# Moving the zeroing of the scatter rows in a fused perceiver layer

**Profile.** One profiled execution on the slowest core, in us unless ns is written; L12 is line 12 of the kernel. 1 busy time (PEld: TensorE's weight loads), 2 busy tenths in 40 slices (PEclk: granted clock), 3 DMA queues, 4 the chain that ended last, 5 costly groups with the idle time before them and its releaser, 6 DMA issues.

```text
span 1467.4 us, 24647 instructions
## 1 busy us (share of the span) xinstructions
PE 1382.4 (94%) x8042; PEld 879.9 (60%) x8043; DVE 781.0 (53%) x1871; ACT 586.5 (40%) x1082; POOL 156.8 (11%) x200
## 2 busy tenths in 40 slices
PE   6879999999999999999996899999999999999997
PEld 5658677686676876768764544444444444444442
DVE  5665876868777777787665532222222222232225
ACT  3565665756747567466670211212112121121100
POOL 1001012020020200302003100000000000000005
PEclk9999999999999999999999999999999999999997
DMA  9793142341322412325028807524325166100005
GB/s 363 269 351 144 52 154 92 116 161 50 134 102 104 182 50 109 127 79 209 29 91 329 320 28 279 217 83 158 135 105 196 44 256 249 44 21 21 14 15 172
DMA packets 53568, 207.52 MB, mean 141 GB/s; under 512 B 4902, under 2 KB 5012, under 8 KB 47388
## 3 DMA queue, kind: packets, MB, share of 16 engines
q1 hardware_dynamic: 40320, 123.14, 22.7%
q0 software_dynamic: 13184, 83.89, 14.9%
q10 hardware_dynamic: 28, 0.01, 0.0%
HBM read 144.11 MB, written 62.91 MB: 141 GB/s over the span
## 4 chain that ended last, share of the span: by engine, by line
PE 80%; DVE 8%; ACT 4%; issue 4%; POOL 2%; DMA 1%; SPq 0%; DVEq 0%; ACTq 0%; POOLq 0%
PE bank L624 22%; PE bank L1466 8%; PE bank L1424 7%; PE bank L606 6%; PE bank L608 5%; PE bank L607 5%; PE bank L1387 4%; PE bank L1492 4%; PE bank L1408 3%; PE bank L616 3%; PE bank L1433 2%; PE bank L1448 2%; PE bank L1514 2%; ACT moe_w L954 2%; DVE moe_w L1115 2%
## 5 line engine op out<-in xcount | busy, mean ns | idle before, releaser
L624 PE MATMUL bank<-moe_w,arena 128*128 x736 | 330.9, 592 | 0.0
L492 DVE SCALAR_TENSOR_TENSOR arena<-bank,now_scales,arena 128x512 f32<-128x512 f32 x92 | 69.1, 751 | 344.0 <-PE bank L608 344.0
L624 PEld LDWEIGHTS bank<-moe_w,arena 128*128 128x128 f32 x736 | 132.7, 190 | 132.5 <-issue 132.5
L1424 PE MATMUL bank<-moe_w 128*128 128x257 f32 x768 | 189.8, 385 | 6.5 <-DVE moe_w L886 6.5
L429 ACT ACTIVATE arena<-arena 128x512 f32<-128x512 f32 x92 | 58.3, 633 | 335.7 <-DVE arena L492 335.7
L1424 PEld LDWEIGHTS bank<-moe_w 128*128 128x128 f32 x768 | 138.2, 192 | 25.6 <-DVE moe_w L886 5.8
L606 PE MATMUL bank<-moe_w,arena 128*128 x368 | 139.7, 379 | 1.3 <-POOL pool_mark L384 1.3
L607 PE MATMUL bank<-moe_w,arena 128*128 x368 | 139.5, 379 | 0.0
L608 PE MATMUL bank<-moe_w,arena 128*128 x368 | 139.5, 379 | 0.0
L1466 PE MATMUL bank<-moe_w 128*128 128x512 f16 x384 | 114.4, 379 | 10.0 <-ACT moe_w L943 7.0
L929 ACT ACTIVATE moe_w<-bank,cols,ugain 128x512 f32<-128x512 f32 x96 | 74.6, 777 | 61.6 <-PE bank L1467 60.8
(11 more groups left out here) (234 smaller groups left out, 2158.4 us busy)
## 6 DMA issues: line engine op xcount, KB each, us to landing
moe_w<-w_halves POOLq DMA_DIRECT2D x8, 4096.0 KB, 13.2
moe_w<-in_L_ffn_w_dram POOLq DMA_DIRECT2D x8, 4096.0 KB, 24.4
w_halves<-moe_w SPq DMA_DIRECT2D x48, 512.0 KB, 3.1
xs_rows<-blocks SPq DMA_DIRECT2D x8, 2048.0 KB, 14.8
moe_w<-in_L_ffn_w_dram SPq DMA_DIRECT2D x16, 1024.0 KB, 6.3
arena<-in_ctx_dram SPq DMA_DIRECT2D x32, 384.0 KB
arena<-in_L_ffn_w_dram SPq DMA_DIRECT2D x8, 1024.0 KB, 4.8
blocks<-in_L_ffn_w_dram SPq DMA_DIRECT2D x8, 1024.0 KB, 4.8
```

The lines of the kernel that those rows point to most:

```text
L492: nc.vector.scalar_tensor_tensor(out=h_sb[:, fb % 2, :], in0=bank[fb % 2][:, :], scalar=now_scales[:, KD:KD + 1], in1=b1_rows[:, bass.ds(s ...
L624: last = nc.tensor.matmul(Y[:, :], hT_sb[:, fb % 2, c, :], moe_flat[:, bass.ds((e % 2) * 16384 + 8192 + (4 * fb + c) * DIM, DIM)], start=( ...
L1424: last = nc.tensor.matmul(bank[h][:, 0:KEYS], qkT[:, c, b, h * P:(h + 1) * P], cnT[:, b % 2, c, :], start=(c == 0), stop=(c == KC - 1))
```

**Timings so far.**

- median of three runs: 1471.23 us (1470.09 to 1471.26)
- the profiled execution: 1469.05 us, span 1467.4 us
- PE busy: 1382.4 us, 94%
- DVE busy: 781.0 us, 53%
- ACT busy: 586.5 us, 40%
- POOL busy: 156.8 us, 11%
- queue q1 (SyncE's), share of 16 DMA engines: 22.7%, 123.14 MB
- period of a middle group: 93 us

**Computes.**

```python
x = x + xattn(layernorm(x), ctx_768, ...)   # 16 heads of 64, context layer norm, softmax over 257 keys
x = x + attn(layernorm(x), W_qkv, W_o)      # 16 heads of 32, over the 32 tokens of a batch
x = x + moe(layernorm(x), ...)
# moe:
logits = (x @ gate_w + gate_b) / 0.9
topk_vals, topk_idx = top_k(logits, 2)      # softmax over the two
h = gelu(x @ w1[e] + b1[e]); y_e = h @ w2[e] + b2[e]
out = layernorm(sum of gate_prob * y_e)
```

**Change tried.** Before, SyncE writes three of the nine pieces of zeros ahead of the first group, and six within it, behind its first two context loads; the third raw load of the first group, which overwrites blocks, waits for all of them, and so do GpSimd and VectorE before the second group. Now all nine are issued behind the first group's part of the queue, once GpSimd has cleared blocks for the first time; VectorE waits for them before it first writes into blocks in a group, and GpSimd before a scatter.

```diff
-            def group(g, nxt, zero):
+            def group(g, nxt):
...
                         if later:
                             sp.wait_ge(b_full, B_FILLS * (g - 1) + PV_AT + 1)
                         else:
-                            sp.wait_ge(xs_zeroed, 16 * (EXPERTS + 1))
+                            sp.wait_ge(zeros_ok, 1)
                         raw_load(g, 2)
...
                     if nxt:
                         ctx_load(sp, g + 1, b)
-                    for e in zero[3 * b:3 * b + 3]:
-                        zero_rows(e)
...
-            sp.wait_ge(zeros_ok, 1)
-            for e in range(ZERO_FIRST):
-                zero_rows(e)
             sp.wait_ge(setup_full, 8)
             raw_load(0, 0)
-            group(0, True, range(ZERO_FIRST, EXPERTS + 1))
+            group(0, True)
+            sp.wait_ge(blocks_zero, 1)
+            for e in range(EXPERTS + 1):
+                zero_rows(e)
             with sp.Fori(1, GROUPS - 1) as g:
-                group(g, True, ())
-            group(GROUPS - 1, False, ())
+                group(g, True)
+            group(GROUPS - 1, False)
...
             def scatter(g):
                 pool.wait_ge(slots_ready, g + 1)
+                pool.wait_ge(xs_zeroed, 16 * (EXPERTS + 1))
...
             body(0, True, False, True)
-            pool.wait_ge(xs_zeroed, 16 * (EXPERTS + 1))
             body(1, True, True, True)
...
             def ss_turn(g, q):
                 if q == 0:
                     dve.wait_ge(blocks_zero, g + 1)
+                    dve.wait_ge(xs_zeroed, 16 * (EXPERTS + 1))
...
             dve.wait_ge(consts, 7)
-            dve.wait_ge(xs_zeroed, 16 * (EXPERTS + 1))
             with dve.Fori(1, GROUPS - 1) as g:
```

More of the change, by code:

```diff
@@ L53 @@
 LAST_AT = (0, 32, 64)
-ZERO_FIRST = 3
 FB = FF // 512
```

**After the run.** The kernel now needs 0.56% more time.

The changed kernel takes 1478.22 us (median of five, 1475.95 to 1482.14) where the kernel before takes 1471.23 us (1469.38 to 1471.26): a ratio of 1.0056, 95% interval 1.0038 to 1.0074, so slower by 0.4% to 0.7%. The profiled execution, at 1482.14 us, is the slowest of its five; its span is 1480.5 us.

What follows compares the result with a forecast made beforehand. TensorE, busy for 94% of the span, was taken to set the time. 9.5 us won at the first hole and 12 us lost at the second gave +2.5 us, 1474 us, range 1465 to 1480.

Steps and rivals of the forecast that it cites:

- First hole: First group: VectorE waits 6.09 us for a context load queued behind zeros, TensorE then idles 5.86 us; forecast to go.
- The worth of that: Before the second group: about 9.5 us come back, 3.5 us of them from the low 1.2 GHz clock after the wait.
- Second hole: Third group's first batch: its context load, issued after the zeros on the same queue, makes VectorE, then TensorE wait.
- Its length: Wait for the third group's context load: about 10 us on VectorE, 8.5 us on TensorE, zeros ending near 180 us.
- Low clock after the new hole: After TensorE's wait for the third group's context: a low clock as before, costing 3.5 us more.
- The wait for all zeros before the first write into blocks: In ss_turn: comes later than the wait for the third group's context and ends inside it, so no added cost.
- The moved wait in the scatter: GpSimd's wait for the zeros, moved to before a scatter: costs nothing.

**Why the prediction held, and which of its terms were off.**

The forecast was slower by 2.5 us, 1474 us, range 1465 to 1480; measured 1478.22 us, slower by 7.0 us. The main cause of the measured outcome: the 17.0 MB of zeros, moved to the start of the second group, keep SyncE busy issuing for 40.12 us, the third group's context load behind them arrives at 181.36 us, and TensorE stands still for 15.40 us for work that needs it. With half of the zeros left out and all else as in the changed kernel, the kernel took 1459.63 us, 18.8 us less than the changed kernel beside it; with all zeros written, but three of the nine pieces at their early place, it took 1462.17 us.

That the median lies inside the range is in part luck. With the terms as the traces have them the same sum is 1471.23 - 6.3 + 17.8 = 1482.7 us, above the range.

- First hole, forecast to close: right. VectorE's 6.09 us wait for a context load in the first group is gone, and TensorE's wait after it fell from 5.86 to 0.77 us. With the zeros out of that place, and no second hole, the kernel is faster than before (1459.63 us with half of the zeros, 1462.17 us with three pieces early and six late, 1463.31 us with all of them late, on GpSimd's queue and read from another tile, against about 1470 us).
- The worth of that, forecast 9.5 us: mis-sized. In the traces it is 6.3 us. The idle time gave back 5.1 us, and the low clock behind it only 1.2 us of the forecast 3.5 us: the 32 matmuls of the first group's output projection took 10.02 us, then 8.83 us. TensorE still waited 0.77 and 1.53 us there and was busy for 1.47 of the 3 us from 105 to 108 us, and the clock fell once more, to 0.50 in the window from 108 to 111 us. In two of the other versions it stayed at 1.00 and the same matmuls took 7.14 us.
- Second hole at the context load of the third group's first batch, with norm_probs and the transposes behind it: right in its place and its chain, line for line.
- Its length, forecast 10 us on VectorE and 8.5 us on TensorE: mis-sized, 16.66 and 15.40 us, and this is the largest miss. The sum had the zeros' 17.0 MB at the rate of the kernel before as 42 to 45 us from 137 us on in the old time; at 374 GB/s they are 45.6 us already, which is 12 us of wait. The rate held (376 GB/s), but from the first issue of the zeros to the arrival of the context passed 50.2 us (131.12 to 181.36): the last halves store ahead of the zeros, 1.0 MB, and the context itself, 0.4 MB, had to go through too, and 18.5 MB at 376 GB/s are 49 us. The work that TensorE had in hand, 1.3 us, was close to the 1.5 us of the forecast.
- Low clock after the new hole, forecast 3.5 us: it is there, and costs 2.4 us (7.59 us in place of 5.22 us for the same instructions).
- The wait for all zeros before the first write into blocks, forecast to end inside the hole: right, the write at 193.10 us shows no wait, but as a second gate it was nearly as large. With the zeros on GpSimd's queue the context came in time (a wait of 0.56 us) and this wait took 12.61 us, TensorE's 13.00 us: 1475.95 us. With the zeros read from another tile too, so that neither wait stands, all 17.0 MB go beside the second group's work and the kernel takes 1463.31 us; in its trace at most 0.7 us are left that the traffic could cost.
- The moved wait in the scatter, forecast to cost nothing: right; the first scatter comes at 230.66 us, 49 us after the context load that stood behind the zeros.

So 6.3 us won and 17.8 us lost in the traces, 11.4 us in all, where the forecast had 9.5 and 12. That the medians differ by 7.0 us and not by 11.4 us is explained in part at most. The time around the change, from the first group's first context load to the third group's, repeats within 0.3 us in two traces of each kernel. But the traces are of executions about 2 us below the median of the kernel before, and 3.9 and 1.4 us above that of the changed kernel; what differs in an execution at the median, no trace shows.

**What to carry to other kernels.**

Bulk writes that nothing was waiting for had two prices here: what stands behind them in the same queue, and what reuses the memory that they are read from. Before moving one, divide the bytes (with all that is ahead of and behind it in the queue) by the rate that the trace shows, and lay that length over the next load that an engine needs and the next write to the source tile. Here the 17.0 MB, with what went through the queue ahead of them and the load behind, needed 50 us, the next need came after 33.6 us, and splitting it into a piece of 6.3 MB in an idle place and one of 10.7 MB after it was enough.

**What the runs showed of the hardware.**

With much ahead in its queue, SyncE was held up in issuing. It took 40.12 us to issue nine writes of 17.0 MB, and 0.81 us for two stores of 1.0 MB just before; GpSimd, on its own queue, issued the same nine in 7.89 us:

```profile
132.12 7.89 POOL L787 DMA_DIRECT2D xs_rows<-blocks  x9
```

That is a line of the timeline of the kernel with the zeros on GpSimd's queue; its DMA view from 134 to 184 us has the two queues (packets, MB, share of the 16 engines), GpSimd's first:

```profile
q0 software_dynamic: 4279, 16.95, 90.1%
q1 hardware_dynamic: 444, 1.84, 9.2%
```

From its issue to VectorE's start the context load took about the same in both, 9.7 us (171.68 to 181.36) and 9.3 us (153.03 to 162.36); what the other queue won is that it could be issued 17.0 us sooner, counted from the first group's first context load.

The Trainium skill's page DMA: Bandwidth & Descriptors, section Issuing engines are not separate DMA queues, says that transfers issued by scalar, sync or gpsimd run on the same 16 DMA engines and interleave. By that the context load passes among the zeros while the whole rate stays as it was, and the traces agree: 376 GB/s with one queue, 377 GB/s with two, and a wait of 0.56 us for the context. The section adds that several issuing engines save only the time of the issue, "which is usually small relative to the DMA itself"; here it was 40.12 us on SyncE, not small beside the 45 us that 17.0 MB take at 376 GB/s, and the measurement decides.

TensorE's low clock was not tied to a single long wait: in the first group it fell after waits of 0.77 and 1.53 us in four of six executions with the first hole closed, and in the other two it stayed at 1.00 through the same waits, for 1.7 us less. So a difference of under 2 us between two such kernels is no evidence until this clock has been compared.
